# Two transformer layers on one core: the three-way split of the projections, spread over ScalarE, VectorE and GpSimd

## The chip, the cores and the metric

The kernel runs on one core of one Trainium2 chip. The metric is the device time of one execution in microseconds; less is better. A run of the kernel before is given by the median of three.

## What is computed

x is 2048 rows of 256 numbers, the context 1601 rows of 256. Three attentions of 16 heads of width 16 follow one another: one over the context, a causal one with rotary positions over x itself, and a causal one over the context and x together. Between the second and the third lies a mixture of eight experts (the best two for each row), and a dense feed-forward network ends the kernel. Cut to what matters here:

```python
q = x @ Wq (+ b_q)           # k, v likewise
scores = einsum("bhqd,bhkd->bhqk", q, k) * DK ** -0.5     # DK = 16
out = einsum("bhqk,bhkd->bhqd", softmax(scores), v)
```

## The kernel before

The program is a row of eleven stages. All engines meet in a barrier behind each stage, and what the stages hand on goes through memory in HBM: the queries and keys as `q_parts`, `k_parts_ctx`, `k_parts_own`, the values as `v_ctx`, `v_own`. The stages are Setup, Context, Prepare 0, Attention 0, Prepare 1, Attention 1, ExpertRows, Experts, Prepare 2, Attention 2 and FeedForward. Each engine has its own list of instructions for a stage, written out by hand, and semaphores tie the lists together.

An attention multiplies queries and keys as sums of three bf16 parts each, so that the product has the precision of float32. The class `Project` makes these parts. It stands in Context (16 jobs, for the keys of attentions 0 and 2 from the context), Prepare 0 (8 jobs, the queries), Prepare 1 (16 jobs, queries and keys, with the rotary turn) and Prepare 2 (16 jobs, queries and keys). A job is a block of 128 features by 512 columns (65 columns at the end of the context). Before, a job goes this way:

- TensorE multiplies into bank n % 3 of PSUM (line 236), in Prepare 1 a second time into bank 3 + n % 3 with the weights of the turned heads. Job n waits until the numbers of job n - 3 have been copied out of the bank.
- VectorE copies the numbers out of the bank into `full`, a ring of four, adds the bias and applies the scale (line 305 with a bias, line 308 without). In Prepare 1 it multiplies by the cosine and sine tables (lines 295 and 297) and adds the two (line 302).
- ScalarE rounds `full` to the high part in bf16 (line 263). VectorE subtracts it from `full` (line 314), ScalarE rounds the rest to the middle part (line 269), and VectorE subtracts once more, which gives the low part (line 320).
- SyncE issues one DMA for the three parts (line 341, 384 KB), and the slot of the ring of four can be used again when it has landed.

VectorE's list is staggered: in its step n it does the copy of job n, the first subtraction of job n - 1 and the second of job n - 2. Beside the jobs, TensorE makes the values (lines 246 and 249, blocks of 128 rows), ScalarE copies them out of banks 6 and 7 (line 276) into a ring of four, and SyncE stores them (line 334), in the order values of step n, parts of job n. There are 26 such blocks in Context, none in Prepare 0, and 16 each in Prepare 1 and 2. In Context the first normalization of x is woven in: on VectorE lines 468, 470, 478 and 484 ahead of every second step, on ScalarE squares (line 499) and on GpSimd a power (line 508). Prepare 0, Prepare 2 and Attention 1 otherwise leave GpSimd nearly idle. Line 191 is ScalarE's copy of transposed blocks, ahead of the projections.

In an attention, ScalarE takes the exponential of the scores out of PSUM (line 902), TensorE makes the scores (lines 830 and 847) and their product with the values (line 866), VectorE finds the peaks (line 928), and GpSimd masks squares of the diagonal (line 1013) and splits the peaks (lines 997 to 1004).

Of the kernel before, what the change touches and what calls it, by code (L numbers as in the profile page):

```python
# [11 lines left out]
P = 128  # L12
S = 2048
# [39 lines left out]
def build(nc, a, out):  # L53
    with ExitStack() as ctx:
# [139 lines left out]
        class Project:  # L194
# [5 lines left out]
            def __init__(self, take, src, jobs, value_jobs, cos=None, sin=None):  # L200
                self.src, self.jobs, self.value_jobs, self.cos, self.sin = src, jobs, value_jobs, cos, sin
                self.full = take(4, QB)
# [4 lines left out]
                self.rope = take(2, QB) if cos is not None else None  # L207
                self.projected = sem("project_projected")
                self.full_ready = sem("project_full_ready")
# [4 lines left out]
                self.rotated = sem("project_rotated")  # L214
# [11 lines left out]
            def pe(self, eng):  # L226
                for n in range(self.steps):
                    if n < len(self.jobs):
                        j = self.jobs[n]
                        if n >= 3:  # L230
                            eng.wait_ge(self.full_ready, n - 2)
                        for bank, w in ((n % 3, j["w"]), (3 + n % 3, j.get("turned"))):
                            if w is None:
                                continue
                            for k in range(KH):
                                last = eng.matmul(PS[:, bank, 0:j["n"]], w[:, k, j["half"] * P:(j["half"] + 1) * P],  # L236
                                                  self.src[:, k, j["c0"]:j["c0"] + j["n"]],
                                                  start=(k == 0), stop=(k == KH - 1))
                        last.then_inc(self.projected, 1)
# [12 lines left out]
            def act(self, eng, between=None):  # L252

                eng.wait_ge(self.values_set, 2)
                for n in range(self.steps + 1):
                    if between is not None:
                        between(n)
                    if n < len(self.jobs):
# [6 lines left out]
                    if 1 <= n <= len(self.jobs):  # L265
# [3 lines left out]
                        eng.activation(self.parts[:, m % 4, 1, 0:w], self.full[:, m % 4, 0:w],  # L269
                                       ACT.Copy).then_inc(self.middle_ready, 1)  # L270
                    for m in self.values_at(n) if n < self.steps else ():
# [4 lines left out]
                        eng.activation(self.values[0:r, m % self.SLOTS, :, 0:DK],  # L276
                                       PS[0:r, 6 + m % 2, 0:D].rearrange("p (h d) -> p h d", h=H),
                                       ACT.Copy).then_inc(self.value_staged, 1)

            def dve(self, eng, between=None):  # L280
                turned = 0
                for n in range(len(self.jobs) + 2):
                    if between is not None:
                        between(n)
                    if n < len(self.jobs):
                        j = self.jobs[n]
                        w, full = j["n"], self.full[:, n % 4, 0:j["n"]]
                        eng.wait_ge(self.projected, n + 1)
                        if n >= 4:
                            eng.wait_ge(self.low_ready, n - 3)  # L290
                        if j.get("turned") is not None:
                            rope = slice(j["c0"], j["c0"] + w)
                            if n:
                                eng.wait_ge(self.full_ready, n)
                            eng.scalar_tensor_tensor(out=self.rope[:, 0, 0:w], in0=PS[:, n % 3, 0:w], scalar=j["scale"],
                                                     in1=self.cos[:, rope], op0=ALU.mult, op1=ALU.mult)
                            eng.scalar_tensor_tensor(out=self.rope[:, 1, 0:w], in0=PS[:, 3 + n % 3, 0:w],
                                                     scalar=j["scale"], in1=self.sin[:, rope], op0=ALU.mult,
                                                     op1=ALU.mult).then_inc(self.rotated, 1)
                            turned += 1  # L300
                            eng.wait_ge(self.rotated, turned)
                            eng.tensor_tensor(full, self.rope[:, 0, 0:w], self.rope[:, 1, 0:w],  # L302
                                              ALU.add).then_inc(self.full_ready, 1)
                        elif j.get("bias") is not None:
                            eng.tensor_scalar(full, PS[:, n % 3, 0:w], j["bias"], j["scale"], ALU.add,
                                              ALU.mult).then_inc(self.full_ready, 1)
                        else:
                            eng.tensor_scalar(full, PS[:, n % 3, 0:w], j["scale"], None,
                                              ALU.mult).then_inc(self.full_ready, 1)
                    if 1 <= n <= len(self.jobs):  # L310
                        m = n - 1
                        w = self.jobs[m]["n"]
                        eng.wait_ge(self.high_ready, m + 1)
                        eng.tensor_tensor(self.full[:, m % 4, 0:w], self.full[:, m % 4, 0:w],
                                          self.parts[:, m % 4, 0, 0:w], ALU.subtract).then_inc(self.rest_ready, 1)
                    if n >= 2:
                        m = n - 2
                        w = self.jobs[m]["n"]
                        eng.wait_ge(self.middle_ready, m + 1)
                        eng.tensor_tensor(self.parts[:, m % 4, 2, 0:w], self.full[:, m % 4, 0:w],  # L320
                                          self.parts[:, m % 4, 1, 0:w], ALU.subtract).then_inc(self.low_ready, 1)

            def pool(self, eng):
                eng.memset(self.values, 0.0).then_inc(self.values_set, 1)
                eng.wait_ge(self.values_set, 1)
                eng.memset(self.values[:, :, :, DK:DK + 1], 1.0).then_inc(self.values_set, 1)

            def sp(self, eng):
                for n in range(self.steps):
# [7 lines left out]
                    if n < len(self.jobs):  # L337
                        j = self.jobs[n]
# [1514 lines left out]
```

## Time and profile before

| | |
|---|---|
| median of three runs | 3165.27 us (3159.29 to 3166.14) |
| the profiled execution | 3162.49 us, its span 3160.8 us |
| TensorE busy | 2852.0 us, 90% of the span |
| VectorE busy | 2041.6 us, 65% |
| ScalarE busy | 1687.5 us, 53% |
| GpSimd busy | 255.5 us, 8% |

The profiled execution lies 2.78 us under the median. The span is measured from the first to the last instruction; 1.7 us lie around it. The four stages with projections lie, from the span's start, at 13 to 97.2 us (Context), 97.2 to 128 us (Prepare 0), 760 to 881 us (Prepare 1, with the output of attention 0 ahead of it) and 1865 to 1923.5 us (Prepare 2).

### The profile page before, as it was taken

Reading aid. Unit: us, or ns where it says so; the run is one execution under the profiler, and the core shown is the slowest. Engines: PE = TensorE matmul, PEld = TensorE weight load, DVE = VectorE, ACT = ScalarE, POOL = GpSimd, SP = SyncE. Lnnn points to the kernel's source line nnn. Section 1 sums busy time; section 2 is a strip of 40 time slices with the busy share of each in tenths; the row PEclk is TensorE's granted clock in tenths of the full one; section 3 lists DMA queues with packets and bytes.
Section 4 is the critical chain, followed back from the end, with each engine's and each line's share of the span. In section 5 each row is a group of like instructions: output and inputs, shape, how many; then the busy total and the mean of one; then the engine's idle time right before and its main releaser. Section 6 shows DMA issues by size and latency. Waiting matters only on the chain. (4 is left out here: it accounts for less than half of the span.)

```text
span 3160.8 us, 45194 instructions
## 1 busy us (share of the span) xinstructions
PE 2852.0 (90%) x16446; PEld 1295.5 (41%) x16447; DVE 2041.6 (65%) x3717; ACT 1687.5 (53%) x3689; POOL 255.5 (8%) x436
## 2 busy tenths in 40 slices
PE   7699999998949999954999836999999999999997
PEld 4233333333523444342666522333343334333354
DVE  4598888882658888441222246888888888886123
ACT  3257777776315766820112121566777777778621
POOL 1000000000010111113000041000000000000000
PEclk8789999999969999976999966899999999999999
DMA  6700202001260220053010149100310220000100
GB/s 218 173 6 11 37 16 37 11 1 47 103 122 12 50 50 17 1 178 114 30 32 31 35 128 177 28 6 6 42 35 6 29 43 11 6 1 2 34 7 20
DMA packets 135965, 151.33 MB, mean 48 GB/s; under 512 B 16144, under 2 KB 115033, under 8 KB 135516
## 3 DMA queue, kind: packets, MB, share of 16 engines
q1 hardware_dynamic: 132700, 140.39, 18.0%
q0 software_dynamic: 3072, 8.39, 0.8%
q8 instruction: 118, 1.93, 0.3%
q14 instruction: 75, 0.61, 0.1%
HBM read 95.91 MB, written 52.24 MB: 47 GB/s over the span
## 5 line engine op out<-in xcount | busy, mean ns | idle before, releaser
L928 DVE TENSOR_REDUCE arena<-PS 128x1 f32<-128x512 f32 (+3 forms) x2784 | 1646.6, 661 | 302.0 <-PE PS L830 300.4
L902 ACT ACTIVATE arena<-PS 128x512 f32<-128x512 f32 (+4 forms) x2944 | 1399.6, 628 | 629.1 <-PE PS L847 628.0
L830 PE MATMUL PS<-arena 96*128 96x512 bf16 (+7 forms) x3824 | 991.9, 331 | 84.3 <-DMA arena<-k_parts_own 55.0
L847 PE MATMUL PS<-arena 99*128 99x512 bf16 (+4 forms) x2944 | 944.9, 372 | 14.0 <-DMA arena<-arena 7.7
L866 PE MATMUL PS<-arena 128*32 128x512 f32 (+4 forms) x5888 | 664.2, 570 | 0.7 <-ACT arena L902 0.3
L830 PEld LDWEIGHTS PS<-arena 96*128 96x128 bf16 x3824 | 331.7, 99 | 611.7 <-DVE arena L928 208.9
L847 PEld LDWEIGHTS PS<-arena 99*128 99x128 bf16 (+1 forms) x2944 | 276.8, 99 | 411.2 <-ACT arena L902 112.0
L866 PEld LDWEIGHTS PS<-arena 128*32 128x32 f32 (+1 forms) x5888 | 155.4, 109 | 306.8 <-issue 219.0
L1423 ACT ACTIVATE arena<-PS 128x352 f32<-128x352 f32 x78 | 36.1, 463 | 330.0 <-PE PS L1366 330.0
L1366 PE MATMUL PS<-arena 128*128 x624 | 203.3, 470 | 2.5 <-DVE arena L1553 2.5
L1561 DVE TENSOR_TENSOR arena<-PS,arena 128x352 f32<-128x352 f32 x78 | 40.9, 524 | 201.2 <-ACT arena L1423 201.2
L1013 POOL TENSOR_SCALAR_AFFINE_SELECT arena<-arena 128x512 f32<-128x512 f32 x128 | 81.1, 635 | 879.1 <-ACT arena L902 877.7
L1366 PEld LDWEIGHTS PS<-arena 128*128 128x128 f32 x624 | 113.6, 192 | 65.9 <-issue 16.9
L236 PE MATMUL PS<-arena 128*128 128x512 f32 (+1 forms) x288 | 131.6, 593 | 5.0 <-DMA arena<-in_w_kv 2.8
L1387 PE MATMUL PS<-arena 128*128 x468 | 115.2, 388 | 0.8 <-ACT arena L1435 0.8
L964 DVE RECIPROCAL arena<-PS 128x16 f32<-128x16 f32 x48 | 12.0, 249 | 139.0 <-PE PS L875 138.6
L830 PE MATMUL PS<-mask_qk,identity 128*128 128x128 bf16 (+1 forms) x576 | 101.5, 223 | 0.0
L182 PE MATMUL PS<-identity,XN 128*128 128x128 f32 x160 | 32.4, 373 | 73.6 <-PEq L1799 69.6
L499 ACT ACTIVATE arena<-XN 128x256 f32<-128x256 f32 x96 | 38.7, 404 | 111.7 <-DVE XN L470 99.4
L997 POOL CAST arena<-arena 128x16 bf16<-128x16 f32 x48 | 9.4, 196 | 1056.0 <-DVE arena L943 1036.9
L1387 PEld LDWEIGHTS PS<-arena 128*128 128x128 f32 x468 | 82.6, 189 | 22.0 <-issue 14.0
L263 ACT ACTIVATE arena<-arena 128x512 bf16<-128x512 f32 (+1 forms) x56 | 33.8, 603 | 97.6 <-DVE arena L302 48.3
(140 smaller groups left out, 1563.4 us busy)
## 6 DMA issues: line engine op xcount, KB each, us to landing
arena<-q_parts SPq DMA_DIRECT2D x288, 64.0 KB, 2.4
arena<-k_parts_own SPq DMA_DIRECT2D x48, 256.0 KB, 9.2
arena<-k_parts_ctx SPq DMA_DIRECT2D x48, 200.1 KB, 12.0
q_parts<-arena SPq DMA_DIRECT2D x24, 384.0 KB, 2.5
v_own<-arena SPq DMA_DIRECT2D x32, 256.0 KB, 2.8
arena<-v_own SPq DMA_DIRECT2D x8, 1024.0 KB
v_ctx<-arena SPq DMA_DIRECT2D x24, 256.0 KB, 3.0
arena<-v_ctx SPq DMA_DIRECT2D x8, 768.0 KB
```

Source lines behind the costliest of these rows:

```text
L236: last = eng.matmul(PS[:, bank, 0:j["n"]], w[:, k, j["half"] * P:(j["half"] + 1) * P], self.src[:, k, j["c0"]:j["c0"] + j["n"]], start=(k ...
L499: last = eng.activation(self.squares[:, t, :], self.xn[:, t, :], ACT.Square, accum_out=stats[:, 2, t:t + 1])
L830: last = eng.matmul(PS[:, bank, at:at + w], lhs, rhs, start=(x == 0), stop=(x == len(todo) - 1))
L847: eng.matmul(PS[0:r, bank, q0:QB], self.k[par][0:SCORE_ROWS, j, k0:k0 + r], self.q[b][0:SCORE_ROWS, j, q0:QB], start=True, stop=True).then ...
L866: last = eng.matmul(PS[VW * j:VW * (j + 1), self.GATHERED, q0:QB], self.v[par][0:r, t, j, :], self.probs[count % self.DEEP][0:r, j, q0:QB] ...
L902: eng.activation(self.probs[count % self.DEEP][0:r, j, q0:QB], PS[0:r, bank, q0:QB], ACT.Exp).then_inc(self.probs_ready, 1)
L928: eng.tensor_reduce(self.peaks[n % 2][:, G * s + j:G * s + j + heads, c], PS[:, bank, 0:self.width(self.pieces[n % NB][k])].rearrange("p ( ...
L1013: eng.affine_select(square, square, pattern=[[0, G], [1, P]], compare_op=ALU.is_ge, fill=fill, base=0, channel_multiplier=-1).then_inc(sel ...
L1366: last = eng.matmul(PS[:, 2 * c + g, 0:FC], self.x_turned[par][:, h, :], w.rearrange("p a f -> p (a f)"), start=(h == 0), stop=(h == KH - 1))
L1387: last = eng.matmul(PS[:, 6, 0:D], self.hidden_turned[par][0:r, f, :], w, start=(f == 0), stop=(f == FT - 1))
L1423: eng.activation(self.silu[c], PS[:, 2 * c, 0:self.FC], ACT.Silu).then_inc(self.activated, 1)
L1561: eng.tensor_tensor(self.hidden[par][:, c * self.FC:(c + 1) * self.FC], PS[:, 2 * c + 1, 0:self.FC], self.silu[c], ALU.mult).then_inc(self ...
```

## The change

The scale leaves the projections; the exponential multiplies by it (`scale=SCALE`). The copy `full` goes away. Without a rotary turn, ScalarE rounds the high part straight out of the bank (adding the bias where there is one), and VectorE subtracts it from the bank's numbers in one instruction, which gives `rest`; the bank is free after that. ScalarE makes the middle part from `rest` as before, and GpSimd makes the low part. With the turn, VectorE multiplies by the tables as before into a ring of two, GpSimd adds the two products, and the rest goes as above. The copy of the values out of PSUM moves from ScalarE to VectorE. The low part is made one step earlier in the lists. In Context, GpSimd's powers are woven into its new list; in Prepare 1 they stand ahead of it. The diff's core:

```diff
 pe:
-    eng.wait_ge(self.full_ready, n - 2)
+    eng.wait_ge(self.rest_ready if self.cos is None else self.rotated, n - 2)
 act:
-    eng.wait_ge(self.values_set, 2)
     for n in range(self.steps + 1):
-        if n < len(self.jobs):
-            eng.wait_ge(self.full_ready, n + 1)
-            eng.activation(self.parts[:, n % 4, 0, 0:j["n"]], self.full[:, n % 4, 0:j["n"]],
-                           ACT.Copy).then_inc(self.high_ready, 1)
+        if n < self.steps:
+            high, w = self.parts[:, n % 4, 0, 0:j["n"]], j["n"]
+            if self.cos is not None:
+                eng.wait_ge(self.full_ready, n + 1)
+                eng.activation(high, self.rest[:, n % 4, 0:w], ACT.Copy).then_inc(self.high_ready, 1)
+            elif j["bias"] is not None:
+                eng.wait_ge(self.projected, n + 1)
+                eng.activation(high, PS[:, n % 3, 0:w], ACT.Identity,
+                               bias=j["bias"]).then_inc(self.high_ready, 1)
+            else:
+                eng.wait_ge(self.projected, n + 1)
+                eng.activation(high, PS[:, n % 3, 0:w], ACT.Copy).then_inc(self.high_ready, 1)
...
-        for m in self.values_at(n) if n < self.steps else ():
-            eng.activation(self.values[0:r, m % self.SLOTS, :, 0:DK], ..., ACT.Copy)
 dve:
+    eng.wait_ge(self.values_set, 2)
+    late = int(self.cos is not None)
+    for n in range(self.steps + late):
+        if late and n < self.steps:
+            eng.wait_ge(self.projected, n + 1)
+            if n >= 2:
+                eng.wait_ge(self.full_ready, n - 1)
+            eng.tensor_tensor(self.rope[:, n % 2, 0, 0:w], PS[:, n % 3, 0:w], self.cos[:, rope], ALU.mult)
+            eng.tensor_tensor(self.rope[:, n % 2, 1, 0:w], PS[:, 3 + n % 3, 0:w], self.sin[:, rope],
+                              ALU.mult).then_inc(self.rotated, 1)
+        m = n - late
+        if m >= 0:
+            eng.wait_ge(self.high_ready, m + 1)
+            if late:
+                eng.tensor_tensor(rest, rest, high, ALU.subtract).then_inc(self.rest_ready, 1)
+            else:
+                if m >= 4:
+                    eng.wait_ge(self.low_ready, m - 3)
+                if j["bias"] is not None:
+                    eng.scalar_tensor_tensor(out=rest, in0=PS[:, m % 3, 0:w], scalar=j["bias"], in1=high,
+                                             op0=ALU.add, op1=ALU.subtract).then_inc(self.rest_ready, 1)
+                else:
+                    eng.tensor_tensor(rest, PS[:, m % 3, 0:w], high,
+                                      ALU.subtract).then_inc(self.rest_ready, 1)
+        for m in self.values_at(n) if n < self.steps else ():
+            eng.wait_ge(self.value_projected, m + 1)
...
+            eng.tensor_copy(self.values[0:r, m % self.SLOTS, :, 0:DK], ...)
 pool:
+    for n in range(self.steps + late):
+        if late and n < self.steps:
+            eng.wait_ge(self.rotated, n + 1)
+            eng.tensor_tensor(self.rest[:, n % 4, 0:w], self.rope[:, n % 2, 0, 0:w],
+                              self.rope[:, n % 2, 1, 0:w], ALU.add).then_inc(self.full_ready, 1)
+        m = n - late
+        if m >= 0:
+            eng.wait_ge(self.middle_ready, m + 1)
+            eng.tensor_tensor(self.parts[:, m % 4, 2, 0:w], self.rest[:, m % 4, 0:w],
+                              self.parts[:, m % 4, 1, 0:w], ALU.subtract).then_inc(self.low_ready, 1)
 Attention.act:
     eng.activation(self.probs[count % self.DEEP][0:r, j, q0:QB], PS[0:r, bank, q0:QB],
-                   ACT.Exp).then_inc(self.probs_ready, 1)
+                   ACT.Exp, scale=SCALE).then_inc(self.probs_ready, 1)
```

## Rows read from the trace of the kernel before

**Rows 1.** Busy time by stretch: us, engines' busy us (count), TensorE clock, DMA.

```profile
13.00:97.20 84.20, 70.62 (x220) 40.78 (x220) 40.01 (x68) 35.04 (x98) 6.75 (x5) 0.85 0.68 233
...
760.00:881.00 121.00, 101.14 (x315) 56.28 (x314) 72.87 (x136) 42.56 (x120) 11.18 (x8) 0.93 0.29 101
1865.00:1923.50 58.50, 48.24 (x160) 29.54 (x160) 30.34 (x48) 28.80 (x56) 2.01 (x2) 0.91 0.76 229
```

**Rows 2.** Timeline, Prepare 0, steady state and end: start us, us, engine, line.

```profile
104.81 14.00 PE L236 MATMUL PS<-arena 128*128 128x512 f32 x32 [0.69 <-ACT arena L191]
...
112.14 0.74 DVE L305 TENSOR_SCALAR arena<-PS,cols 128x512 f32<-128x512 f32 x1
...
114.00 0.74 DVE L305 TENSOR_SCALAR arena<-PS,cols 128x512 f32<-128x512 f32 x1
...
122.05 1.47 DVE L320 TENSOR_TENSOR arena<-arena 128x512 bf16<-128x512 f32 x2
```

**Rows 3.** Timeline of Prepare 1: two jobs of VectorE, SyncE's last store.

```profile
865.78 0.69 DVE L295 SCALAR_TENSOR_TENSOR arena<-PS,arena 128x512 f32<-128x512 f32 x1 [1.08 <-PE PS L236]
...
870.08 0.69 DVE L295 SCALAR_TENSOR_TENSOR arena<-PS,arena 128x512 f32<-128x512 f32 x1 [1.08 <-PE PS L236]
...
875.66 1.00 SPq L341 DMA_DIRECT2D k_parts_own<-arena  x1
```

**Rows 4.** Timeline, end of Prepare 2: VectorE's last copy, SyncE's stores.

```profile
1913.88 0.69 DVE L308 TENSOR_SCALAR arena<-PS 128x512 f32<-128x512 f32 x1 [0.69 <-PE PS L236]
...
1915.80 0.36 SPq L341 DMA_DIRECT2D k_parts_own<-arena  x1
...
1918.14 1.01 SPq L341 DMA_DIRECT2D k_parts_own<-arena  x1
```

**Rows 5.** Windows of the same end, columns as in rows 1.

```profile
1918.00:1919.00 1.00, 0.00 (x0) 0.00 (x0) 0.00 (x0) 0.00 (x0) 0.00 (x0) 0.82 1.00 359
...
1921.00:1922.00 1.00, 0.00 (x0) 0.00 (x0) 0.00 (x0) 0.00 (x0) 0.00 (x0) 0.50 0.58 194
```

**Rows 6.** Groups by line and shape: count, busy us, mean ns, idle before.

```profile
L1013 POOL TENSOR_SCALAR_AFFINE_SELECT arena<-arena 128x512 f32<-128x512 f32 x128 | 81.1, 635 | 879.1 <-ACT arena L902 877.7
...
L1004 POOL TENSOR_TENSOR arena<-arena 128x16 bf16<-128x16 f32 x48 | 10.5, 218 | 3.8
...
L1002 POOL CAST arena<-arena 128x16 bf16<-128x16 f32 x48 | 9.4, 196 | 3.1
```

**Rows 7.** The same view for ScalarE.

```profile
L902 ACT ACTIVATE arena<-PS 128x512 f32<-128x512 f32 x2432 | 1231.2, 656 | 558.3 <-PE PS L847 557.6
...
L263 ACT ACTIVATE arena<-arena 128x512 bf16<-128x512 f32 x52 | 32.8, 630 | 97.6 <-DVE arena L302 48.3 <-DVE arena L308 31.5 <-DVE arena L305 15.7
...
L191 ACT ACTIVATE arena<-PS 128x512 f32<-128x512 f32 x54 | 31.9, 596 | 44.3 <-PE PS L182 43.4
...
L191 ACT ACTIVATE arena<-PS,cols 128x512 f32<-128x512 f32 x8 | 5.2, 682 | 1.5 <-PE PS L182 1.5
```

**Rows 8.** Timeline of Context around the pause of TensorE.

```profile
54.63 0.40 ACT L499 ACTIVATE arena<-XN 128x256 f32<-128x256 f32 x1
...
55.95 0.64 ACT L276 ACTIVATE arena<-PS 128x256 f32<-128x256 f32 x2
...
56.37 0.80 PE L246 MATMUL PS<-arena 128*128 128x256 f32 x1 [1.67 <-ACT arena L276]
```

**Rows 9.** Windows of Context behind it, columns as in rows 1.

```profile
56.00:68.00 12.00, 11.63 (x21) 5.83 (x22) 3.09 (x8) 2.44 (x10) 1.91 (x1) 0.50 0.37 131
```

**Rows 10.** Timeline, GpSimd's power alone and beside line 484 of VectorE.

```profile
34.28 1.00 POOL L508 TENSOR_TENSOR stats<-stats,minus_half 128x4 f32<-128x4 f32 x1 [26.03 <-DVE stats L478]
...
53.54 1.91 POOL L508 TENSOR_TENSOR stats<-stats,minus_half 128x4 f32<-128x4 f32 x1 [8.26 <-DVE stats L478]
```

**Rows 11.** Timeline, end of Context: ScalarE waits for a slot; SyncE's last store.

```profile
88.30 0.38 ACT L276 ACTIVATE arena<-PS 128x256 f32<-128x256 f32 x1 [1.73 <-DMA v_ctx<-arena]
...
92.79 0.55 SPq L341 DMA_DIRECT2D k_parts_ctx<-arena  x1
```

More of the change, by code:

```diff
@@ L206, in __init__ @@
                 self.values_set = sem("project_values_set")
-                self.rope = take(2, QB) if cos is not None else None
+                self.rope = take(2, 2, QB) if cos is not None else None
                 self.projected = sem("project_projected")
+                self.rotated = sem("project_rotated")
                 self.full_ready = sem("project_full_ready")
@@ L227, in pe @@
                 for n in range(self.steps):
-                    if n < len(self.jobs):
-                        j = self.jobs[n]
-                        if n >= 3:
-                            eng.wait_ge(self.full_ready, n - 2)
[L232 to L239, printed above, removed]
+                    j = self.jobs[n]
+                    if n >= 3:
+                        eng.wait_ge(self.rest_ready if self.cos is None else self.rotated, n - 2)
+                    for bank, w in ((n % 3, j["w"]), (3 + n % 3, j.get("turned"))):
+                        if w is None:
+                            continue
+                        for k in range(KH):
+                            last = eng.matmul(PS[:, bank, 0:j["n"]], w[:, k, j["half"] * P:(j["half"] + 1) * P],
+                                              self.src[:, k, j["c0"]:j["c0"] + j["n"]],
+                                              start=(k == 0), stop=(k == KH - 1))
+                    last.then_inc(self.projected, 1)
                     for m in self.values_at(n):
@@ L268, in act, with dve @@
                         eng.wait_ge(self.rest_ready, m + 1)
-                        eng.activation(self.parts[:, m % 4, 1, 0:w], self.full[:, m % 4, 0:w],
+                        eng.activation(self.parts[:, m % 4, 1, 0:w], self.rest[:, m % 4, 0:w],
                                        ACT.Copy).then_inc(self.middle_ready, 1)
+            def dve(self, eng, between=None):
+                eng.wait_ge(self.values_set, 2)
+                late = int(self.cos is not None)
+                for n in range(self.steps + late):
+                    if between is not None:
+                        between(n)
+                    if late and n < self.steps:
+                        j = self.jobs[n]
+                        w, rope = j["n"], slice(j["c0"], j["c0"] + j["n"])
+                        eng.wait_ge(self.projected, n + 1)
[6 more added lines that the diff above has]
+                    if m >= 0:
+                        j = self.jobs[m]
+                        w = j["n"]
+                        rest, high = self.rest[:, m % 4, 0:w], self.parts[:, m % 4, 0, 0:w]
+                        eng.wait_ge(self.high_ready, m + 1)
[10 more added lines that the diff above has]
+                                                  ALU.subtract).then_inc(self.rest_ready, 1)
@@ L275, in act @@
                             eng.wait_ge(self.value_stored[m % self.SLOTS], 16 * (m // self.SLOTS))
[L276 to L321, printed above, removed]
@@ L346, in sp, with feature_jobs @@
                     eng.wait_ge(self.value_stored[i], 16 * len(range(i, len(self.value_jobs), self.SLOTS)))
-        def feature_jobs(w, dst, width, scale=1.0, bias=None, turned=None):
-            return [dict(w=w, turned=turned, bias=None if bias is None else bias[:, half:half + 1], scale=scale,
+        def feature_jobs(w, dst, width, bias=None, turned=None):
+            return [dict(w=w, turned=turned, bias=None if bias is None else bias[:, half:half + 1],
                          dst=dst, half=half, c0=c0, n=min(QB, width - c0))
```

41 lines of the change are left out of this document (24 added, 17 removed).

## The prediction

> **What bounds the kernel now.** I read the busy time by stretch first, since the change touches only four short stretches, 294.5 us together, and the exponential. In Context, Prepare 1 and Prepare 2 TensorE is busy 70.62 of 84.20 us, 101.14 of 121.00 us and 48.24 of 58.50 us, against 40.01, 72.87 and 30.34 us of VectorE [rows 1]. The reader is to see that VectorE, which the change relieves most, is not what these stages wait for in their middle. The timelines show it job by job. In Prepare 1 VectorE starts a job every 4.30 us and waits 1.08 us for TensorE each time [rows 3]: TensorE sets the pitch. In Prepare 2 it waits 0.69 us for TensorE [rows 4]. Prepare 0 alone is different. It has no values, so TensorE has little to do, and VectorE starts its copies 1.86 us apart with no wait of its own [rows 2], which is its three instructions end to end, while TensorE takes 14.00 us for the eight jobs. So the change can gain in the pitch of Prepare 0, and everywhere at the end of a stage, where the last job still has to pass through all engines, be stored and land before the barrier.
>
> Those ends I read next, from the timeline and the narrow windows. In Prepare 2 VectorE takes over the last product at 1913.88 us, but the last store is issued at 1918.14 us [rows 4], and the DMA engines move about 350 GB/s with a share of 1.00 until 1921.6 us [rows 5] (0.58 of the last window is busy). The end is therefore a queue of stores as much as a chain of instructions: five of them (three of 384 KB, two of 256 KB) are issued from 1915.80 us on [rows 4], 1664 KB, which at 350 GB/s take 4.8 us. In Context ScalarE waits 1.73 us for a stored slot near the end, and the last store is issued at 92.79 us [rows 11].
>
> **The change part by part.** The instruction that I have to price without a row is GpSimd's subtraction, 128x512 with two inputs, 56 times, and its addition, 16 times. From below the nearest row is the affine select of the same size, with one input, 0.635 us. For the second input I take the difference between a two-input and a one-input instruction of 16 elements, 218 - 196 = 22 ns [rows 6], times 32: 0.70 us. Together 1.3 us, and that is the value I take. From above, the 218 ns for 16 elements times 32 would be 7.0 us if none of it were fixed; as 512 elements with one input take 0.635 us, and not 32 x 196 ns = 6.3 us, nearly all of the short instruction is fixed, and I stay near the lower end. What decides is the pitch of each stage: the subtraction stays hidden in Prepare 0 up to 1.87 us, in Prepare 2 up to about 2.6 us (VectorE's 3 x 0.63 us and its wait of 0.69 us), and in Prepare 1, where GpSimd has two instructions a job, up to 4.30 / 2 = 2.15 us.
>
> By the Trainium skill (GPSIMD Engine Reference, Elementwise, side-by-side cycle accounting) an addition of two tensors of 2048 float32 takes GpSimd 4497 ns against 2293 ns on VectorE; a quarter of that is 1.12 us, an estimate from that page, and the sum below would come out 0.2 us better at each end of a stage. The page's advice to leave elementwise work on VectorE speaks against the change.
>
> *ScalarE.* The high part read from the bank costs 0.596 us, or 0.682 us with a column for the bias, where it cost 0.630 us from SBUF [rows 7]: nothing to speak of. It loses the copies of the values. *VectorE* loses a copy of 0.74 or 0.69 us and a subtraction per job and gains the copies of the values. In the middle of the TensorE-bound stages all this is worth nothing.
>
> *Prepare 0.* The pitch falls from 1.86 us to that of TensorE, 14.00 / 8 = 1.75 us: 7 x 0.11 = 0.8 us [rows 2]. Behind the last product the chain was copy 0.74, high 0.63, subtraction 0.68, middle 0.63, low 0.69 us, and now is high 0.68, subtraction 0.69, middle 0.63, low 1.3 us; GpSimd does the low parts of jobs 6 and 7 back to back, so the last one ends some 3.9 us behind the last product (104.8 + 14.0 us), at about 122.7 us, where the last low part now ends at 123.52 us [rows 2]. I book -0.8 us for pitch and end together, between 0 and -1.5.
>
> *Prepare 2.* The low part is made one step earlier in the lists, so the store of job 13 leaves about 2.1 us sooner, and the queue at the end is shorter: behind it three stores of 1024 KB instead of five. The last low part: last product at 1913.9, high to 1914.5, middle of job 14 to 1915.1, low of job 14 to 1916.5, low of job 15 to 1917.8 us. Its store is issued then, 0.3 us before 1918.14 [rows 4], and finds the queue shorter: it lands at about 1920.5 instead of 1921.6 us [rows 5]. I book -1.0 us, between 0 and -2.
>
> *Prepare 1.* TensorE's pitch stays. At the end GpSimd stands in the chain twice (the addition, then the low part, with job 14's low part between): the two turned products end at 871.4 us (870.08 plus two instructions), addition to 872.7, high to 873.4, middle of job 14 to 874.0, its low part to 875.4, the last to 876.7 us. The store of job 15 was issued at 875.66 us [rows 3]. It leaves 1.0 us later and finds a shorter queue: +0.7 us, between 0 and +2.
>
> *Context.* The stores of the key parts leave one step earlier, and so the slots for the values come free sooner; the wait of 1.73 us shown and its like [rows 11] shrink. The DMA engines have slack in the stage as a whole, with a share of 0.68 [rows 1]. I book -1.5 us, between 0 and -3. VectorE now has the ticks of the normalization and the copies of values in one list. ScalarE squares until 55.0 us, and only then come the high part, VectorE's subtraction, and the copy of the values that TensorE waits for; that gives 56.1 us where the copies now start at 55.95 us and TensorE resumes at 56.37 us [rows 8]. So this pause stays, about as long as it is.
>
> *The exponential* has its factor in the instruction; I book 0 for 2944 of them, with the mean of 656 ns [rows 7] as the row to compare. If it took a column for it, as line 191 does with a gain (682 against 596 ns), it would be 0.09 x 2944 = 250 us of ScalarE, which TensorE would cover in part. *Waits:* VectorE instead of ScalarE waits for the set values; GpSimd has set them before the first product in every stage. A TensorE job waits for a subtraction now and not for a copy, about 0.7 us later, with two banks in between: 0.
>
> The sum is -1.5 - 0.8 + 0.7 - 1.0 = -2.6 us against the profiled execution's 3162.49 us, which gives 3159.9 us. That execution lies 2.8 us under the median; on the median the forecast is 3162.7 us, and 3162.5 us in round numbers.
>
> **The rivals.** *A: the clock is kept in Context.* TensorE pauses 1.67 us before 56.37 us, waiting for ScalarE's copy of the values, and behind that its granted clock is 0.50, the lower of the two levels, all through the 12 us from 56 to 68 us, with TensorE busy 11.63 us of them [rows 8, 9], at 1.2 instead of 2.4 GHz. If the pause went or shrank enough, half of this would be saved, 6 us and what the low stretch reaches beyond the window, 7 us in all as I take it, and the time would be 3155.5 us. For it speaks that the copies leave ScalarE, where they stand behind four squares; against it that VectorE's list makes them wait for the same squares, through the high part. *B: GpSimd becomes the bound, and the kernel gets slower.* Its power of four numbers takes 1.00 us alone and 1.91 us where VectorE subtracts or multiplies two tensors in SBUF at the same time [rows 10]. If the subtraction is held so and takes double, 2.6 us, Prepare 0 loses 7 x 0.7 = 5 us, Prepare 1 16 x (5.2 - 4.3) = 14 us and the ends 1.3 us each in five places, 7 us: 3188 us. It decides from 2.15 us a piece on. Against it: VectorE's own subtraction now has one input in PSUM except in Prepare 1, and VectorE has less to do. The Trainium skill (GPSIMD Engine Reference, Key points) has the two engines contend for SBUF where a VectorE instruction has two SBUF inputs; by that rule, the trace agrees. *C: the ends are covered anyway*, because stores queue at 350 GB/s [rows 5] whenever they are issued, or what starts earlier just meets the next stage's loads. Then nothing comes of it: 3165 us.
>
> **How the numbers follow.** The forecast has a chance of 0.52 (its own range 3157 to 3168 us: the bounds of its four terms sum to -6.5 and +2, and the runs before spread over 7 us), A 0.20, C 0.16, B 0.12. The predicted time is the forecast's. The range reaches from A with its spread, 3152 us, to 3169 us, above C; B is left out. A measurement of this kernel can tell about 0.2%, 6.3 us, from no change. Faster by more than that: A, with 0.17 of its 0.20, and a part of the forecast, 0.11, where TensorE's clock comes back sooner behind a stage that ends earlier: 0.28. Slower: B, with 0.12, and 0.02 of other cases: 0.14. Within it: 0.58.
>
> **What would show it.** The subtraction on GpSimd at 1.1 to 1.5 us in the groups by line; Prepare 0's high parts 1.73 us apart; the last store of Prepare 2 issued at about 4.0 us behind the last product and the stage 1 us shorter; Prepare 1 0.7 us longer; a pause of TensorE near 54.6 us in Context, with the clock at 0.50 behind it; the exponential at 656 ns. The forecast is wrong if the pause or the low clock is gone (A), if GpSimd takes over 2 us a piece or TensorE waits for VectorE in Prepare 1 (B), or if the exponential's mean has risen.

## The result and the profile after

The changed kernel takes 3153.97 us (median of seven runs, 3151.59 to 3158.00) against 3163.49 us of the kernel before on the same occasion: a ratio of 0.9973, 95% interval 0.9963 to 0.9984. Run once more on another occasion, as a kernel of its own among the experiments, it took 3157.09 us (twelve runs) against 3160.80 us: 0.9991, interval 0.9983 to 1.0000. It is faster, by 3.7 us on one occasion and 9.5 us on the other, of 3160; the two intervals barely touch, and the second reaches up to no change, so I claim no more than that. The forecast was 3162.5 us, the range 3152 to 3169 us; it was reckoned from the median of three runs of before, 3165.27 us, and the seven runs give 3163.49 us.

The profiled execution has a span of 3156.0 us (3157.73 us in all), near the slow end of its seven runs; the one before had 3160.8 us. The page's first part:

```profile
PE 2847.4 (90%) x16446; PEld 1292.7 (41%) x16447; DVE 1998.3 (63%) x3663; ACT 1667.5 (53%) x3631; POOL 339.9 (11%) x508
```

VectorE has lost 43 us and ScalarE 20 us, GpSimd has gained 84 us, and the span has shrunk by 4.8 us: hardly any of the relief reaches the end. Busy time by stretch for the four touched stages, in the columns of [rows 1]:

```profile
13.00:91.50 78.50, 66.58 (x220) 38.95 (x220) 34.55 (x62) 25.84 (x72) 18.89 (x21) 0.89 0.73 249
91.50:120.60 29.10, 19.89 (x64) 10.54 (x64) 6.00 (x8) 14.42 (x24) 11.22 (x11) 0.85 0.78 188
754.00:875.50 121.50, 101.43 (x314) 56.50 (x313) 57.49 (x120) 37.08 (x104) 55.56 (x40) 0.92 0.28 99
1860.00:1917.30 57.30, 48.24 (x160) 29.51 (x160) 16.35 (x32) 22.71 (x40) 20.44 (x18) 0.92 0.79 233
```

In Prepare 1 and 2 TensorE is as busy as before, 101.43 and 48.24 us, although VectorE does 15 and 14 us less. The first stage is the one to look at: TensorE's own busy time fell from 70.62 us [rows 1] to 66.58 us with the same 220 instructions. The same work in less time is for the most part a matter of its clock.

The lengths of the stages, each from its first instruction to the first one of the next, in us; the last two columns are the changed kernel's two profiles:

| stage | before | after | after, again |
|---|---|---|---|
| Context (with Setup) | 97.20 | 91.50 | 91.16 |
| Prepare 0 | 30.80 | 29.09 | 29.23 |
| Attention 0 | 623.50 | 624.46 | 625.99 |
| Prepare 1 (with the output of attention 0) | 129.56 | 130.47 | 129.88 |
| Attention 1 | 470.49 | 471.29 | 470.70 |
| ExpertRows and Experts | 514.13 | 513.93 | 512.35 |
| Prepare 2 | 57.87 | 56.61 | 56.68 |
| Attention 2 | 1050.04 | 1051.60 | 1047.17 |
| FeedForward | 187.19 | 187.07 | 186.54 |

The four touched stages went from 315.4 us to 307.7 and 307.0 us: 8 us, in two profiles of the changed kernel against one of before. The others moved by +3.0 us in one profile and -2.6 us in the other, Attention 2 alone by 4.4 us between two executions of one and the same kernel. That is why the profiled span shows only 4.8 us, and why the experiments below are read by the lengths of stages first.

The groups by line and shape show the price that I had to bound, the subtraction (line 341) and the addition (line 335) on GpSimd:

```profile
L341 POOL TENSOR_TENSOR arena<-arena 128x512 bf16<-128x512 f32 x52 | 59.9, 1156 | 114.2 <-ACT arena L277 114.1
...
L335 POOL TENSOR_TENSOR arena<-arena 128x512 f32<-128x512 f32 x16 | 25.9, 1620 | 16.4 <-DVE arena L294 16.4
```

The timeline around TensorE's pause in Context, for [rows 8]:

```profile
53.88 0.40 ACT L514 ACTIVATE arena<-XN 128x256 f32<-128x256 f32 x1
...
54.27 0.30 ACT L268 ACTIVATE arena<-PS,cols 128x65 bf16<-128x65 f32 x1
...
54.61 0.28 DVE L308 SCALAR_TENSOR_TENSOR arena<-PS,cols,arena 128x65 f32<-128x65 f32 x1 [0.77 <-ACT arena L268]
54.81 0.74 DVE L318 COPY arena<-PS 128x256 f32<-128x256 f32 x2
...
55.28 1.13 PE L247 MATMUL PS<-arena 128*128 128x256 f32 x4 [1.30 <-DVE arena L318]
```

and the windows behind it, for [rows 9]:

```profile
54.00:57.00 3.00, 1.72 (x7) 1.01 (x7) 1.14 (x4) 1.44 (x6) 1.83 (x2) 1.00 0.00 0
57.00:64.00 7.00, 7.00 (x13) 2.97 (x13) 2.05 (x4) 0.23 (x1) 0.57 (x2) 0.51 0.62 196
64.00:68.00 4.00, 4.00 (x17) 2.76 (x16) 1.90 (x4) 1.63 (x4) 1.59 (x3) 1.00 0.27 78
```

The pause is still there, 1.30 us instead of 1.67 us, and by the chain that I had worked out: squares, high part, subtraction, copy of the values. But the stretch at 1.2 GHz behind it is 6.8 us and not 13.7 us, by the trace's record of the granted clock. Not all of the 13.7 us cost something before. They began at 54.97 us, while TensorE still paused, and ended at 68.62 us, as the clock of 0.92 in this window of the kernel before shows (0.62 us of it at the lower level):

```profile
68.00:72.00 4.00, 4.00 (x13) 2.38 (x13) 1.90 (x4) 1.55 (x4) 0.00 (x0) 0.92 0.41 113
```

So TensorE worked 12.25 us at the lower clock, from 56.37 us on, and now 6.83 us. Work done in the 5.4 us between them takes half the time at 2.4 GHz: 2.7 us gained. Context has a second such stretch, at the start of its projection, before and after. The windows of the kernel before and of the changed one:

```profile
22.00:28.00 6.00, 5.94 (x10) 2.91 (x10) 0.75 (x1) 2.25 (x9) 0.00 (x0) 0.53 1.09 387
```

```profile
22.00:28.00 6.00, 6.00 (x12) 2.85 (x13) 1.18 (x2) 2.05 (x9) 0.00 (x0) 0.64 1.09 387
```

TensorE works 5.6 us of it at the lower clock before and 4.4 us after: 0.6 us gained. This one differs between executions of one kernel (3.4 us in the changed kernel's second profile).

### The profile page after: what moved, and what is told of

The parts are those of the page before. It is cut to its first block and busy times, and to the rows that moved or that the text cites. A ratio compares the mean times of both kernels' runs of the same rounds, so it can differ in the third digit from the quotient of the medians.

```text
span 3156.0 us, 45152 instructions
## 1 busy us (share of the span) xinstructions
PE 2847.4 (90%) x16446; PEld 1292.7 (41%) x16447; DVE 1998.3 (63%) x3663; ACT 1667.5 (53%) x3631; POOL 339.9 (11%) x508
## 5 line engine op out<-in xcount | busy, mean ns | idle before, releaser
L926 ACT ACTIVATE arena<-PS 128x512 f32<-128x512 f32 x48 | 29.6, 616 | 94.7 <-PE PS L882 94.7
```

## The experiments

Two theories stood against each other for Context, which holds most of the gain: that the length of the pause and of the low clock behind it decides (clock theory), or that the stores leave a step earlier (store theory). A third question was whether the gain elsewhere needs GpSimd. Each kernel has a time against the kernel before in its own session, and a profile, from which the stage lengths are taken. "Low clock" is the stretch in the middle of Context; the one at the start of the projection is in every kernel.

**The scale alone.** The kernel before with this edit (and 1.0 for `SCALE` in the three calls of `feature_jobs`):

```diff
-                                   ACT.Exp).then_inc(self.probs_ready, 1)
+                                   ACT.Exp, scale=SCALE).then_inc(self.probs_ready, 1)
```

> The kernel before with the scale alone moved into the exponential. If the factor costs nothing in the exponential, its mean stays at 628 ns over the 2944 instructions (656 ns for 128x512) and the time within 3 us of the kernel before. If it costs ScalarE anything that reaches the end, the three attentions (623.5, 470.5 and 1050.0 us before; 624.5, 471.3 and 1051.6 us with the whole change) grow by 1 to 1.5 us each, and this kernel is about 3 us slower than before.

Measured: 3160.07 us, ratio 0.9995 (0.9986 to 1.0004). The exponential, in the groups by line of the kernel before and of this one:

```profile
L902 ACT ACTIVATE arena<-PS 128x512 f32<-128x512 f32 (+4 forms) x2944 | 1399.6, 628 | 629.1 <-PE PS L847 628.0
```

```profile
L902 ACT ACTIVATE arena<-PS 128x512 f32<-128x512 f32 (+4 forms) x2944 | 1399.9, 628 | 630.6 <-PE PS L847 629.4
```

Its count and mean are the ones of before, 628 ns. The factor is free. Context took 96.11 us with the same pause of 1.68 us as before, and 10.2 us of low clock where before had 13.7 us: a first sign that the length of the low stretch is not fixed by the kernel. Against this second profile of the old order the changed kernel's Context is 4.6 us shorter, and not 5.7 us.

**No pause in the kernel before.** In `act` and in `dve` of `Project`, the normalization's pieces go last in a step:

```diff
                 for n in range(self.steps + 1):
-                    if between is not None:
-                        between(n)
...
                                        ACT.Copy).then_inc(self.value_staged, 1)
+                    if between is not None:
+                        between(n)
```

> The kernel before with the normalization's pieces of ScalarE and VectorE in Context behind the projection's pieces of a step and not ahead of them. Clock theory: TensorE's pause of 1.67 us before 56.37 us goes, the lower clock behind it (13.7 us) goes with it, and Context is 1.7 + 6.8 = some 8 us shorter, the kernel 7 to 9 us faster than before. Store theory (the change's gain in Context is that the stores of the key parts leave a step earlier): the pause is worth 1.7 us and no more, the lower clock stays or comes elsewhere, the kernel is within 3 us of before.

Measured: 3154.38 us, ratio 0.9969 (0.9957 to 0.9981). Windows of this kernel where before had its pause and its slow stretch:

```profile
48.00:60.00 12.00, 12.00 (x46) 6.72 (x45) 9.71 (x17) 7.24 (x27) 3.83 (x2) 1.00 0.61 214
60.00:80.00 20.00, 19.71 (x76) 13.39 (x75) 14.02 (x27) 10.77 (x24) 1.91 (x1) 1.00 0.64 216
```

TensorE is busy without a gap through the first window and its clock stays at 1.00 in both. Context fell from 97.20 to 89.84 us. A reordering of two calls, with nothing moved between engines, is worth as much as the whole change. The store theory falls as the main account of Context: the stores leave in the old order here, and TensorE's two waits for a slot are still there, 0.29 and 0.98 us. The clock theory stands: the fall of the clock comes with the pause and goes with it.

**The same reordering in the changed kernel.**

> The changed kernel with the same reordering. Clock theory: its pause of 1.30 us before 55.28 us and its 6.8 us of lower clock go, Context falls from 91.5 us by 1.3 + 3.4 = some 4.7 us, the kernel 4 to 5 us faster than the changed one, some 13 us faster than before. Store theory: 1 us at most.

Measured: 3153.50 us, ratio 0.9963 (0.9950 to 0.9976), level with the changed kernel, and Context got longer, 93.85 us. The clock theory had it 4.7 us shorter; the timeline shows why that missed:

```profile
50.11 0.40 ACT L514 ACTIVATE arena<-XN 128x256 f32<-128x256 f32 x1
...
50.51 0.67 ACT L266 ACTIVATE arena<-PS,cols 128x512 bf16<-128x512 f32 x1
...
51.21 0.75 DVE L306 SCALAR_TENSOR_TENSOR arena<-PS,cols,arena 128x512 f32<-128x512 f32 x1 [1.14 <-ACT arena L266]
...
51.88 0.41 DVE L316 COPY arena<-PS 128x256 f32<-128x256 f32 x1
...
52.35 1.79 PE L247 MATMUL PS<-arena 128*128 128x256 f32 x4 [1.00 <-DVE arena L316]
```

The pause is not gone, it has moved to 51.35 us. In the changed kernel the copy of the values stands on VectorE behind the subtraction, which waits for the high part, which stands on ScalarE behind the squares. In the kernel before, the copy stood on ScalarE and had no such chain in front of it once the squares were last. And behind this pause of 1.00 us, shorter than any other, the low clock lasted 13.7 us.

**The copies of the values back on ScalarE** (edit: the block `for m in self.values_at(n)` of `dve` stands at the end of the step in `act`, as `ACT.Copy`).

> The changed kernel with the copies of the values back on ScalarE, at the end of its step as before. If the move of these copies is what shortened the pause in Context, the pause is 1.6 us or more again, the lower clock lasts 13.7 us again and Context is 95 us or more: 3 to 4 us slower than the changed kernel. If the earlier high and low parts are what counts, the time is within 2 us of the changed kernel, some 8 us under before. Prepare 0 has no values and should stay at 29.1 us in either case.

Measured: 3157.52 us, ratio 0.9979 (0.9970 to 0.9988). Context 92.55 us with a pause of 1.36 us and 6.8 us of low clock, Prepare 0 28.72 us, Prepare 2 59.32 us (of this below). The move of the copies is not what shortened the pause; what did is not isolated. The expectation's second case held for the stage (Context 1.1 to 1.4 us longer than in the changed kernel), but the kernel is 4 us under before and not 8.

**All of GpSimd's new work on VectorE**, in the same order of steps:

```diff
+                        eng.wait_ge(self.rotated, n + 1)
+                        if n >= 4:
+                            eng.wait_ge(self.low_ready, n - 3)
+                        eng.tensor_tensor(self.rest[:, n % 4, 0:w], self.rope[:, n % 2, 0, 0:w],
+                                          self.rope[:, n % 2, 1, 0:w], ALU.add).then_inc(self.full_ready, 1)
...
+                    m = n - late - 1
+                    if m >= 0:
+                        eng.wait_ge(self.middle_ready, m + 1)
+                        eng.tensor_tensor(self.parts[:, m % 4, 2, 0:w], self.rest[:, m % 4, 0:w],
+                                          self.parts[:, m % 4, 1, 0:w], ALU.subtract).then_inc(self.low_ready, 1)
```

> The changed kernel with GpSimd's addition and subtraction on VectorE, in the same order of work (the low part of job n behind the rest of job n + 1). VectorE takes 0.69 us for each where GpSimd takes 1.16 and, in Prepare 1, 1.62 us. If GpSimd is the long link in the ends of stages, Prepare 1 loses its +0.9 us and 1 us more (two low parts and one addition, 0.5 to 0.9 us each), Prepare 2 and Prepare 0 lose 0.5 us each: 2 to 3 us faster than the changed kernel. If moving work to GpSimd is what brought the gain (VectorE relieved), it is slower than the changed kernel, by up to the 8 us that the change won.

Measured: 3158.41 us, ratio 0.9993 (0.9984 to 1.0002). Prepare 0 took 28.92 us, so its gain over 30.80 us needs no GpSimd; Prepare 1 130.02 us, Prepare 2 57.20 us, 0.7 us under before, so about half of its gain needs no GpSimd either. The 2 to 3 us that the first case expected at the ends did not come; on the whole it is 3.8 us under before, which the second measurement of the changed kernel doesn't tell from that one. Context took 95.12 us, with the pause grown to 1.90 us and 10.2 us of low clock. Where VectorE's relief shows is Context alone, where it has the normalization as well: the pause is 0.6 us longer there. Whether the longer low clock belongs to that is not shown.

**GpSimd's subtraction twice:**

```diff
                         eng.tensor_tensor(self.parts[:, m % 4, 2, 0:w], self.rest[:, m % 4, 0:w],
-                                          self.parts[:, m % 4, 1, 0:w], ALU.subtract).then_inc(self.low_ready, 1)
+                                          self.parts[:, m % 4, 1, 0:w], ALU.subtract).then_inc(self.once, 1)
+                        eng.wait_ge(self.once, m + 1)
+                        eng.tensor_tensor(self.parts[:, m % 4, 2, 0:w], self.rest[:, m % 4, 0:w],
+                                          self.parts[:, m % 4, 1, 0:w], ALU.subtract).then_inc(self.low_ready, 1)
```

> The changed kernel with GpSimd's subtraction done twice, the second behind the first: 2.4 us in place of 1.16 us a job, and 2.4 + 1.6 = 4.0 us of GpSimd a job in Prepare 1 against TensorE's 4.30 us. By the prediction's rival of a slow GpSimd, Prepare 0 loses 7 x (2.4 - 1.75) = 4.5 us and 1.2 us at its end, Context, Prepare 1 and Prepare 2 their ends alone, 1.2 to 2.4 us each: 10 us slower than the changed kernel, so about level with before. If the ends are covered by the queue of stores, it is within 6 us, nearly all in Prepare 0.

Measured: 3173.65 us, ratio 1.0046 (1.0033 to 1.0058), 17 us over the changed kernel by the ratio of its second measurement and 23 us by the first, more than either account gave. Prepare 0 35.04 us (+6.0, 5.7 computed), Prepare 1 141.28 us (+10.8, where I had counted the end alone). Its timeline in Prepare 1:

```profile
820.90 1.16 POOL L342 TENSOR_TENSOR arena<-arena 128x512 bf16<-128x512 f32 x1 [1.26 <-ACT arena L278]
821.02 1.58 DVE L304 TENSOR_TENSOR arena<-arena 128x512 f32<-128x512 f32 x1
822.14 1.48 POOL L345 TENSOR_TENSOR arena<-arena 128x512 bf16<-128x512 f32 x1
...
823.58 1.27 POOL L336 TENSOR_TENSOR arena<-arena 128x512 f32<-128x512 f32 x1
...
826.12 1.16 POOL L342 TENSOR_TENSOR arena<-arena 128x512 bf16<-128x512 f32 x1 [1.26 <-ACT arena L278]
```

GpSimd's pitch is 5.2 us here, with 3.9 us of it busy, and 4.9 us a few jobs later, where VectorE no longer holds it up and it is busy for 3.6 us: over TensorE's 4.30 us either way. The rest is 1.26 to 1.32 us in which it waits for ScalarE: the addition of job n releases its high part on ScalarE, behind that stands the middle part of job n - 1, and only that releases GpSimd's next subtraction. The two engines wait for each other in turn. In the changed kernel this loop is 1.64 + 1.3 + 1.16 us, and what is left to TensorE's pitch is what GpSimd waits for VectorE ahead of its addition:

```profile
817.44 0.68 DVE L294 TENSOR_TENSOR arena<-PS,arena 128x512 f32<-128x512 f32 x1
...
818.04 0.68 DVE L303 TENSOR_TENSOR arena<-arena 128x512 f32<-128x512 f32 x1
818.20 1.64 POOL L335 TENSOR_TENSOR arena<-arena 128x512 f32<-128x512 f32 x1 [0.24 <-DVE arena L294]
```

0.24 us, and 0.17 us from the next job on: the changed kernel stood close to the slower side.

**Only Prepare 1's addition on VectorE** (the first of the two pieces added in the edit two above; its wait for `low_ready` matters here, since GpSimd still reads the slot).

> The changed kernel with only the addition of Prepare 1 back on VectorE. The addition takes 0.69 us in place of 1.62 us and GpSimd is free for the low part of job 14 earlier, so Prepare 1 ends 1 us sooner, 129.5 us in place of 130.5 us, if its end is a chain of instructions. If it is the queue of stores at 350 GB/s that ends it, nothing changes. Nothing else should change by more than 0.5 us.

Measured: 3157.33 us, ratio 0.9984 (0.9976 to 0.9993). Prepare 1 took 129.19 us where the changed kernel had 130.47 us. Over all profiles: 129.12, 129.19 and 129.22 us with this edit, 129.88 to 130.47 us in six with the addition on GpSimd (the doubled subtraction apart), 130.02 us with all on VectorE, 129.56 to 129.63 us in three of the old order. So the end of Prepare 1 is a chain of instructions, as the first case had it. The whole kernel is not told apart from the changed one by it.

**Both edits** (the normalization last, and Prepare 1's addition on VectorE).

> A candidate for the best version: the changed kernel with the normalization's pieces last in a step of Context and the addition of Prepare 1 on VectorE. If the two gains add, Context is some 5 us and Prepare 1 some 1 us shorter than in the changed kernel, and the time about 3148 us where before is 3163 us. If the lower clock only moves to another place, it is level with the changed kernel.

Measured: 3158.50 us, ratio 0.9981 (0.9969 to 0.9992), no gain. Context again has the pause of 1.00 us and 13.7 us of low clock, 94.21 us. The second case of the expectation held: the pause and the low clock had only moved.

**The changed kernel without a pause.** The copies of the values on ScalarE and the normalization last, which the experiments before had pointed to:

> The changed kernel with the copies of the values on ScalarE and the normalization's pieces last in a step, the order in which the kernel before lost its pause. Clock theory: no pause of TensorE between 22 and 80 us, no lower clock behind it, Context 86 to 88 us where the changed kernel has 91.5 us, the kernel 3 to 5 us faster than the changed one. If the lower clock comes from something else than the pause, Context stays at 91 us or more.

Measured: 3149.39 us, ratio 0.9965 (0.9953 to 0.9978). Windows:

```profile
22.00:50.00 28.00, 27.86 (x84) 14.76 (x85) 13.35 (x18) 14.46 (x45) 7.85 (x7) 0.94 0.87 308
50.00:80.00 30.00, 29.36 (x112) 18.67 (x110) 12.24 (x18) 15.50 (x45) 13.61 (x13) 1.00 0.64 220
```

The 0.94 comes from the low stretch at the start of the projection, which ends at 25.3 us here. No wait of TensorE for another engine is left in the projection of Context, and Context is 86.28 us, where the changed kernel in the same session has 91.16 us. These 4.9 us are the pause of 1.29 us and half of the 6.8 us of low clock, 4.7 us together. The stores have no part in it: in the changed kernel TensorE waits for no slot. As a whole the kernel is 7.7 us under the changed kernel's 3157.09 us, with intervals that don't overlap; Context explains 4.9 of them, and the rest is not explained. Against the changed kernel's first ratio, 0.9973, the intervals do overlap, and the changed kernel with the normalization last, whose pause had only moved, has 0.9963 with a longer Context. What shows the cause is the stage, not the whole time.

**The weights of Prepare 2 first** (the changed kernel; SyncE waits until they have landed before it issues the early loads):

```diff
+                if self.i == 2:
+                    self.weights.wait(eng)
                 self.attention.load_early(eng)
```

> The changed kernel with SyncE, in Prepare 2, waiting until the weights have landed before it issues the eight early loads of keys and values. Prepare 2 took 56.6 to 57.9 us in five profiles and 59.2 to 60.8 us in four others, where TensorE waited 1.9 to 2.5 us for the second weight and then ran 3.4 us at the lower clock. If the early loads behind the weights cause this wait, Prepare 2 is 56.6 us and the slower of the two groups of times (3156 to 3158 us beside 3151 to 3154 us) goes. If not, the spread of the times stays as it was, and Prepare 2 may lose by the later loads.

Measured: 3154.47 us, ratio 0.9981 (0.9972 to 0.9990), 2.6 us under the changed kernel of its session with intervals that overlap. Prepare 2 took 56.48 us, but so it did without the edit in that session (56.68 us), and the times still spread from 3148 to 3159 us. Not settled.

**All three,** and **the changed kernel again.**

> Candidate for the best version: no pause in Context (4 us), Prepare 1's addition on VectorE (1.2 us), the weights of Prepare 2 ahead of the early loads (0 to 3 us). If the three add, 3147 us where the changed kernel is at 3154 us.

> The changed kernel once more, as it is, for a time on the same chip as the three others and a second profile. If the length of the lower clock in Context (6.8 us in its first profile, 13.7 us in the kernel before) belongs to the kernel, it is 6.8 us again and Context 91.5 us; if it is an accident of the run, it may be 10.2 or 13.7 us, each step of 3.4 us longer making Context 1.7 us longer.

Measured: 3150.22 us, ratio 0.9964 (0.9950 to 0.9978), for the three together, 6.9 us under the changed kernel of its session as expected, but no better than the kernel without a pause alone: Context 86.10, Prepare 1 129.12, Prepare 2 57.14 us. The changed kernel again: 3157.09 us, ratio 0.9991 (0.9983 to 1.0000), Context 91.16 us with a pause of 1.29 us and 6.8 us of low clock, as in its first profile.

## Why the prediction held, and where it missed

The measured time lies in the range, the direction was right in the sum, and the outcome fell on the side to which I gave 0.28: faster by more than 0.2% by the first measurement, within it by the second. The forecast of -2.6 us was too small: the touched stages gave -7.8 us in the profile. That the time lies in the range is in part luck. It lies below the forecast's own range, 3157 to 3168 us, and is covered only because the whole range reaches down to rival A's case, which came in part only: the pause shrank by 0.4 us and stayed, and half of the low stretch with it.

- *Context: the step that failed.* I booked -1.5 us, at most -3, and kept the low clock as it was unless the pause went. It gave -5.7 us: 2.7 us from the 5.4 us less that TensorE worked at the lower clock behind the pause, although the pause stayed; 0.6 us from the shorter low stretch at the start; 0.4 us from the shorter pause; and 1.1 us from the two waits of TensorE for a slot, of which [rows 11] showed ScalarE's side and these lines of before show TensorE's; the changed kernel has none:

```profile
85.30 1.13 PE L246 MATMUL PS<-arena 128*128 128x256 f32 x4 [0.15 <-ACT arena L276]
...
88.73 1.08 PE L246 MATMUL PS<-arena 128*65 128x256 f32 x4 [0.98 <-ACT arena L276]
```

  Of the 0.9 us left, TensorE began 0.2 us sooner, from its end to the next stage it is 7.0 us instead of 7.4 us, and 0.3 us stay unassigned. What I had right was the chain that keeps the pause, 1.30 us where I had it "about as long". What was wrong was to make rival A all or nothing. The low stretch has a length of its own, and 2.7 of A's 7 us came true. The experiments show the cause as far as this: no pause, no low stretch, in three kernels of three (the reordered kernel before, the changed kernel without a pause, and that with all three edits). They don't show what sets its length. Pauses of 1.67 and 1.68 us went with 13.7 and 10.2 us (begun within the pause), pauses of 1.29 to 1.36 us with 6.8 us in five profiles, 1.00 us with 13.7 us in two, 1.77 us with 6.8 and 1.90 us with 10.2 us. Nor do they show why the changed kernel's Context had 6.8 us in each of the four profiles that have it as it stands, and the old order more in both of its own.
- *Prepare 0:* -0.8 us booked, -1.7 us measured, and about 1.0 us against the two other profiles of the old order (30.22 and 30.13 us). The high parts come 1.72 us apart at first, as forecast, and later wait for stored slots. The low part of the last job ends 4.1 us behind the last product, 3.9 us worked out.
- *Prepare 2:* -1.0 booked, -1.26 us measured. The last store is issued 51.8 us behind the stage's start instead of 52.5 us, and what is queued ahead of it is less:

```profile
1910.28 2.26 POOL L341 TENSOR_TENSOR arena<-arena 128x512 bf16<-128x512 f32 x2 [1.43 <-ACT arena L277]
...
1912.57 0.42 SPq L356 DMA_DIRECT2D k_parts_own<-arena  x1
...
1917.35 6.18 POOL L1001 MEMSET arena<- 3x7300 f32 x1 [4.81 <-POOLq L1815]
```

  Last issue to the next stage is 4.8 us here and was 5.4 us [rows 4]. The issue itself takes 0.42 us where it took 1.01 us.
- *Prepare 1:* +0.7 booked, +0.9 and +0.3 us measured. The chain with GpSimd in it twice is confirmed by the experiment that takes the addition off it, -0.9 us on the mean of the profiles.
- *GpSimd's price:* 1.3 us taken, 1.156 us measured, and the estimate by the Trainium skill (GPSIMD Engine Reference, Elementwise, side-by-side cycle accounting), 1.12 us, was nearer. My scaling of the second input by 32 overshot. The addition was 1.62 us and not 1.3: it runs while VectorE subtracts two tensors in SBUF, and is 0.4 us shorter, 1.26 and 1.27 us, in the kernel with the doubled subtraction, where the two don't meet.
- *Rival B's threshold* was wrong. I let GpSimd's two instructions in Prepare 1 take 4.30 us together. The true bound is 4.30 - 1.3 = 3.0 us, since GpSimd idles 1.3 us a job for ScalarE. 2.8 us held, 3.6 to 3.9 us cost 10.8 us in the stage.
- *The exponential, the moved waits and the middles of the TensorE-bound stages at 0:* the exponential is shown by its own kernel; in the middle of Prepare 1 and 2 TensorE's busy time is unchanged. That the change is worth what reaches the ends of stages held for three of the four.

## What to carry to other kernels

Ahead of moving work off an engine, look for the instants at which TensorE stops inside a stage that it bounds, and for the granted clock behind each: here one pause of 1.7 us and the lower clock behind it cost Context 7.4 us, and reordering two calls on two engines gave back as much as spreading the work over three. A piece of side work (a normalization) belongs behind what TensorE waits for, on every engine in the chain up to it, or the pause only moves. And when two engines feed each other within a step, the limit on either is the pitch less the time it waits for the other.

## What the runs showed of the hardware

- TensorE's granted clock fell to the lower of its two levels with every pause of 1.0 to 1.9 us in the middle of Context (eleven profiles), and in none of the three without one. It fell 0.3 us into the pause in the kernel before and up to 2.1 us behind its end in others. The low stretch lasted 6.8, 10.2 or 13.7 us although TensorE was busy without a gap from the pause's end on, and its length didn't follow the pause's.
- GpSimd and VectorE hold each other up where both have two inputs in SBUF, and it goes both ways: an addition of 128x512 took GpSimd 1.64 us with VectorE's subtraction in its first half and 1.26 us without, and that subtraction took VectorE 1.58 us instead of 0.68 us when it started 0.12 us behind GpSimd's. The Trainium skill (GPSIMD Engine Reference, Key points) names this contention; the trace agrees, and shows VectorE paying too.
- The same kernel's Attention 2, which the change doesn't touch, took 1051.6 us and 1047.2 us in two executions. The slower one has a stretch of lower clock of 6.8 us that the faster one lacks. So it is in all fourteen profiles: ten have it, and Attention 2 takes 1050.0 to 1051.6 us; four lack it, and it takes 1046.4 to 1048.0 us. Its window, and a window at about the same distance from the stage's start in the faster one:

```profile
2181.00:2188.00 7.00, 7.00 (x33) 3.59 (x32) 5.50 (x11) 5.73 (x11) 0.00 (x0) 0.58 0.00 0
```

```profile
2179.00:2186.00 7.00, 6.95 (x51) 2.82 (x50) 5.78 (x12) 5.97 (x13) 0.00 (x0) 1.00 0.00 0
```

- Prepare 2 took 59.2 to 60.8 us in four profiles and 55.8 to 57.9 us in ten. In those four TensorE waited 1.4, 1.5, 1.9 and 2.5 us for the 512 KB weight ahead of its first projection, in three with 3.4 us of lower clock behind; the fourth is the kernel with GpSimd's doubled subtraction, where the end of the stage is longer by itself. Whether the early loads behind the weight delay it was tried and is open.
